# Normalising the even groups' expert results between the tiles of the following run

## The chip, the cores and the metric

The kernel runs on one core of one Trainium2 chip. The metric is the device time in microseconds; a run's figure is the median of its executions. Operations belong to five engines: TensorE (PE, its weight load PEld), VectorE (DVE), ScalarE (ACT), GpSimd (POOL) and SyncE (SP), each of which works through its own queue in order and meets the others through semaphores.

## The reference

A block of three residual steps on x of 8 x 512 tokens with 128 channels: half an expert layer, a mixer, half an expert layer.

```python
x = L0_attn_x
x = x + 0.5 * ffn(layernorm(x))          # expert layer
x = x + attn(layernorm(x))               # gated convolution and state scan
x = x + 0.5 * ffn(layernorm(x))          # the same expert layer
```

The expert layer (ffn) sends each token to the two of 8 experts with the largest logits. Each expert is a product 128 to 512, a gelu and a product 512 to 128; the two results are added with softmax shares, the layer's input is added, and the sum is normalised once more (mean, variance, eps 1e-12) before a weight and an offset of the channel are applied. This last normalisation is what the change moves.

## The kernel before, in words

**Groups and runs.** The 4096 tokens are two groups g = 0, 1 of 2048, 16 steps of 128 tokens each. The expert layer is worked through in runs r = 0 to 3: runs 0 and 1 are groups 0 and 1 in the first expert layer, runs 2 and 3 the same groups in the second. Between run 1 and run 2 stands the mixer.

**A run's tiles.** A run scatters each token's row twice into slots in DRAM, sorted by expert, and works through TILES = 23 tiles of 256 slots, each with one expert. For tile i SyncE loads the slots transposed (four tiles ahead), TensorE forms the hidden layer (`hidden`, 12 matmuls of 256 columns, into one of two z_ps), ScalarE applies the gelu and writes a half-precision copy of it (`gelu`, L639 and L643), VectorE forms the low half of the split (`split_hidden`, L1113), and TensorE, LAG = 2 tiles later, the result (`result`, 24 matmuls into one of two y_ps), which VectorE scales and biases into tile_y (`take_result`, L1122). SyncE stores it to slot_y. VectorE's order in step i is: split tile i, take the result of tile i - 2, then the extras of that step. gelu(n) waits until tile n - 2 is split, result(n) until tile n is split and the result of n - 2 taken.

**Gather and collection.** When all of a run's results are stored, GpSimd fetches them back for the group's tokens (`gather`, L514): four quads of four steps, in each 4 + 4 indirect DMAs, 32 in all, into `stage`. VectorE adds them with their shares onto xn (`collect_pick`, L1155), a quad in two picks of four instructions. For the even group (runs 0 and 2) this is done in the tile loop of the odd run that follows: from tile COLLECT_FROM = 6 on, every fourth tile waits for a quad's gather and takes its first pick, the next tile its second. So the waits stand at tiles 6, 10, 14 and 18. For the odd group it is done behind the loop.

**Normalisation.** `statistics` takes 16 bn_stats (`measure`, L939), then 19 small instructions on one value per step, most of which wait for the one before (L949 to L969), and publishes `stats_ready`. Of the 16 steps VectorE then normalises the first two quads (L973) and ScalarE, in `apply_norm` (L598), the other two. `combine` weighs the result (L1175) and adds it to resid (L1179). For the even group all of this stands behind the odd run's loop; it is followed, after run 1, by the mixer's own normalisation ("a", 0), the collection of group 1 and the mixer, and after run 3 by the collection of group 1 in two halves, each with its own normalisation and its store.

Of the kernel before, what the change touches and what calls it, by code (L numbers as in the profile page):

```python
# [31 lines left out]
GROUPS = 2  # L32
# [21 lines left out]
QUADS = STEPS // 4  # L54
# [10 lines left out]
def tile_at(n):  # L65

    return Tile(n=n, half=n % 2, half_laps=n // 2, slot=n % RING, slot_laps=n // RING)
# [8 lines left out]
def build(nc, x, projections, w2b_row, ssm_rows, same_channel, WrT_in, br, W1T_in, W1_last, W2T_in, vectors, out):  # L76
    ctx = ExitStack()
    with ctx:
# [231 lines left out]
        def norm_quads(key):  # L310

            at = norm_steps(key)
            quads = range(at.start // 4, at.stop // 4)
            cut = len(quads) // 2 if key in shared_norms else 0
            return quads[:cut], quads[cut:]
# [37 lines left out]
            return [(tile_at(r * TILES + i), owned[i]) for i in range(TILES - LAG, TILES)]  # L353

        SMALL_LOADS, REST_LOADS = 2, 4
        WEIGHT_PARTS = 8
        block = ctx.enter_context(nc.Block())

# [202 lines left out]
        def _(act):  # L561
# [26 lines left out]
                            seqs[:, 3, :, 0:m - 1], ACT.Copy)  # L588
                freed(ins, key)

            def apply_norm(key):

                n, kind, g = norms.index(key), key[0], key[1] % GROUPS
                src = xn if kind == "c" else resid
                act.wait_ge(stats_ready, n + 1)
                for quad in norm_quads(key)[1]:
                    for j in range(4 * quad, 4 * quad + 4):
                        ins = nc.scalar.activation(xn[:, g, j, :], src[:, g, j, :], ACT.Identity,  # L598
                                                   bias=shift[n % 2][:, j:j + 1], scale=rstd[n % 2][:, j:j + 1])
                    ins.then_inc(normed[1], 1)  # L600
# [33 lines left out]
            def gelu(tile):  # L634
                n, half = tile.n, tile.half
                act.wait_ge(z_ready, n + 1)
                if n >= 2:
                    act.wait_ge(h_ready, n - 1)
                nc.scalar.activation(hid[:, half], z_ps[half][:, :, :], ACT.Gelu, scale=INV1).then_inc(gelu_done, 1)  # L639
                if n >= RING:  # L640
                    act.wait_ge(y_ready, n + 1 - RING)
                act.wait_ge(gelu_done, n + 1)
                nc.scalar.activation(hid_hi[tile.slot], hid[:, half], ACT.Copy, scale=SH).then_inc(hi_ready, 1)  # L643

            def tiles(r):
                for i in range(TILES):
                    gelu(tile_at(r * TILES + i))

            def turn_mixer_rows(g):
                for k in range(QUADS):  # L650
# [34 lines left out]
            act.wait_ge(owner_ready, GROUPS)  # L685
            for g in range(GROUPS):
                tiles(g)
            apply_norm(("c", 0, 0))
            apply_norm(("a", 0))
            act.wait_ge(y_ready, GROUPS * TILES)  # L690
            turn_mixer_rows(0)
# [17 lines left out]
            act.wait_ge(owner_ready, RUNS)  # L709
            for g in range(GROUPS):  # L710
                tiles(GROUPS + g)
            for key in norms[-1 - len(HALVES):]:
                apply_norm(key)

        @block.tensor
# [202 lines left out]
        def _(dve):  # L918
# [12 lines left out]
                ins.then_inc(signal, 1)  # L931
                dve.wait_ge(signal, value)

            def measure(key):

                at, g = norm_steps(key), key[1] % GROUPS
                src = (xn if key[0] == "c" else resid)[:, g]
                for j in range(at.start, at.stop):
                    ins = nc.vector.bn_stats(st[:, j, :], src[:, j, :])  # L939
                settle(ins)  # L940

            def statistics(key, eps, measured=False):

                n, at, g = norms.index(key), norm_steps(key), key[1] % GROUPS
                src = (xn if key[0] == "c" else resid)[:, g]
                scale, offset = rstd[n % 2][:, at], shift[n % 2][:, at]
                if not measured:
                    measure(key)
                nc.vector.tensor_tensor(mean[:, at], st[:, at, 1], st[:, at, 4], ALU.add)  # L949
                nc.vector.tensor_tensor(t1[:, at], st[:, at, 1], st[:, at, 4], ALU.subtract)  # L950
                settle(nc.vector.scalar_tensor_tensor(var[:, at], st[:, at, 2], float(D * eps), st[:, at, 5],
                                                      ALU.add, ALU.add))
                nc.vector.tensor_scalar(mean[:, at], mean[:, at], 0.5, None, ALU.mult)
                settle(nc.vector.scalar_tensor_tensor(t1[:, at], t1[:, at], 0.25, t1[:, at], ALU.mult, ALU.mult))

                settle(nc.vector.scalar_tensor_tensor(var[:, at], var[:, at], 1.0 / D, t1[:, at], ALU.mult, ALU.add))
                if n >= 2:
                    wait_normed(dve, norms[n - 2])

                settle(nc.vector.tensor_scalar(t1[:, at].bitcast(I32), var[:, at].bitcast(I32), 1, None,  # L960
                                               ALU.arith_shift_right))
                nc.vector.tensor_scalar(var[:, at], var[:, at], -0.5, None, ALU.mult)
                settle(nc.vector.tensor_scalar(scale.bitcast(I32), t1[:, at].bitcast(I32), -1.0,
                                               float(0x5F3759DF), ALU.mult, ALU.add))
                for _ in range(3):
                    settle(nc.vector.tensor_tensor(t1[:, at], scale, scale, ALU.mult))
                    settle(nc.vector.tensor_tensor(t1[:, at], t1[:, at], var[:, at], ALU.mult))
                    settle(nc.vector.scalar_tensor_tensor(scale, t1[:, at], 1.5, scale, ALU.add, ALU.mult))
                publish(nc.vector.scalar_tensor_tensor(offset, mean[:, at], -1.0, scale, ALU.mult, ALU.mult),  # L969
                        stats_ready, n + 1)  # L970
                for quad in norm_quads(key)[0]:
                    for j in range(4 * quad, 4 * quad + 4):
                        ins = nc.vector.tensor_scalar(xn[:, g, j, :], src[:, j, :], rstd[n % 2][:, j:j + 1],  # L973
                                                      shift[n % 2][:, j:j + 1], ALU.mult, ALU.add)
                    ins.then_inc(normed[0], 1)
# [154 lines left out]
            def step(r):  # L1130

                def of_tile(i, tile, e, before):
                    split_hidden(tile)
                    if before is not None:
                        take_result(*before)
                    if r % GROUPS == 0 and 2 <= i < 2 + GROUPS * QUADS:
                        add_half_b(*divmod(i - 2, QUADS))
                    if r % GROUPS == 1 and i >= COLLECT_FROM:
                        quad, k = divmod(i - COLLECT_FROM, 4)
                        if quad < QUADS and k < 2:  # L1140
                            collect_pick(r - 1, quad, k)
                return of_tile

            COLLECT_FROM = 6

            def tiles(r):
                for tile, e in run_tiles(dve, r, step(r)):
# [119 lines left out]
            dve.sem_inc(proj_ready, 1)  # L1267
            for g in range(GROUPS):
                tiles(g)
            statistics(("c", 0, 0), LN_EPS_FFN)  # L1270
            combine(("c", 0, 0))
            statistics(("a", 0), LN_EPS_BLOCK)
            collect(1, range(0, 2))
# [22 lines left out]
            place(3)  # L1296
            for g in range(GROUPS):
                tiles(GROUPS + g)
            statistics(("c", 2, 0), LN_EPS_FFN)
            combine(("c", 2, 0))  # L1300
            dve.sem_inc(x_final, 1)
            for part in range(len(HALVES)):
# [36 lines left out]
```

## Time and profile before

| | |
|---|---|
| median of 3 runs | 593.96 us (590.44 to 595.22) |
| the profiled execution | 594.67 us, its span 592.9 us |
| granted TensorE clock, mean | 0.808 |
| busy: PE, DVE, ACT, POOL | 66%, 70%, 52%, 49% of the span |

The span runs from the first to the last instruction; the execution's own time has 1.8 us around it. Busy shares are means over stages with different limits. Runs 0 and 1 lie at about 100 to 228 us, the mixer with the routing of the second layer up to 400, runs 2 and 3 up to 532 us.

### The profile page before, as it was taken

How to read it: one execution, taken by the hardware profiler on the slowest of the kernel's cores; microseconds unless marked ns; L12 is line 12 of the kernel's file. 1: busy time of each engine (PE TensorE's matmuls, PEld its weight loads, DVE VectorE, ACT ScalarE, POOL GpSimd, SP SyncE). 2: the span in 40 equal slices, each digit the busy share in tenths (PEclk: the TensorE clock that was granted, in tenths of full speed). 3: DMA queues.
4: the chain of work that ended last, by engine and by line, in shares of the span. 5: the costliest groups of instructions: out<-in, count | busy, mean ns of one | idle time of the engine just before them, and what ended most of it. 6: DMA issues, size and time to landing. Idle time of an engine off the chain costs nothing.

```text
span 592.9 us, 12925 instructions
## 1 busy us (share of the span) xinstructions
PE 391.9 (66%) x4152; PEld 356.7 (60%) x4152; DVE 415.8 (70%) x1044; ACT 306.2 (52%) x391; POOL 291.4 (49%) x301
## 2 busy tenths in 40 slices
PE   0507006999899982196989899457999899970000
PEld 0506005999789971185858795446999799970000
DVE  5589881876568877937897882855866478779346
ACT  2304497888598862222442321307888688852011
POOL 1557577870077723772000057818770277607770
PEclk9755556999999998578888978558999999995555
DMA  8955714565446731120000011123654466622320
GB/s 301 396 139 139 221 49 106 136 149 104 92 121 148 147 79 54 49 54 23 2 1 2 0 37 50 45 49 85 149 149 110 102 126 143 145 69 77 93 84 36
DMA packets 104400, 60.20 MB, mean 102 GB/s; under 512 B 63121, under 2 KB 98962, under 8 KB 103442
## 3 DMA queue, kind: packets, MB, share of 16 engines
q1 hardware_dynamic: 95570, 36.27, 25.3%
q0 software_dynamic: 8192, 16.79, 10.5%
q10 hardware_dynamic: 576, 6.29, 2.5%
q8 instruction: 40, 0.66, 0.5%
q14 instruction: 22, 0.18, 0.1%
HBM read 18.40 MB, written 28.87 MB: 80 GB/s over the span
## 4 chain that ended last, share of the span: by engine, by line
PE 29%; DVE 13%; POOL 12%; issue 7%; DMA 3%; ACT 2%; DVEq 0%; ACTq 0%; POOLq 0%
POOL stage L514 12%; PE y_ps L783 3%; PE y_ps L785 3%; PE y_ps L787 3%; PE z_ps L766 3%; PE z_ps L767 3%; PE z_ps L768 3%; DVE st L939 2%; PE z_ps L735 2%; DMA stage<-slot_y,slots 2%; PE z_ps L720 1%; DMA slot_y<-tile_y 1%; PE aux_ps L815 1%; PE z_ps L855 1%; ACT hid L639 1%
## 5 line engine op out<-in xcount | busy, mean ns | idle before, releaser
L498 POOL DMA_INDIRECT slot_x<-halves,slots x128 | 141.2, 1103 | 134.6 <-DVE slots L1049 86.1
L514 POOL DMA_INDIRECT stage<-slot_y,slots x128 | 139.2, 1087 | 131.6 <-issue 74.5
L639 ACT ACTIVATE hid<-z_ps,scales 128x1024 f32<-128x1024 f32 x92 | 102.3, 1112 | 36.0 <-PE z_ps L768 31.1
L1113 DVE SCALAR_TENSOR_TENSOR split_buf<-hid,scales,split_buf 128x1024 f16<-128x1024 f32 x46 | 59.2, 1286 | 43.2 <-ACT split_buf L643 42.1
L1113 DVE SCALAR_TENSOR_TENSOR turned<-hid,scales,turned 128x1024 f16<-128x1024 f32 x46 | 59.1, 1285 | 32.8 <-ACT turned L643 30.7
L766 PE MATMUL z_ps<-tile_x,W1T 128*128 128x256 f16 x184 | 51.5, 280 | 29.2 <-DMA tile_x<-slot_x 26.3
L783 PE MATMUL y_ps<-W2T,turned 128*128 x368 | 65.3, 221 | 6.1 <-DVE tile_y L1122 4.8
L783 PE MATMUL y_ps<-W2T,split_buf 128*128 x368 | 64.3, 219 | 4.1 <-DVE tile_y L1122 2.5
L787 PE MATMUL y_ps<-W2T,turned 128*128 x368 | 64.8, 221 | 0.0
L785 PE MATMUL y_ps<-W2T,turned 128*128 x368 | 64.8, 220 | 0.0
L787 PE MATMUL y_ps<-W2T,split_buf 128*128 x368 | 64.0, 219 | 0.0
L785 PE MATMUL y_ps<-W2T,split_buf 128*128 x368 | 64.0, 219 | 0.0
L643 ACT ACTIVATE split_buf<-hid,scales 128x1024 f16<-128x1024 f32 x46 | 52.8, 1148 | 4.1
L643 ACT ACTIVATE turned<-hid,scales 128x1024 f16<-128x1024 f32 x46 | 52.8, 1148 | 4.1
L598 ACT ACTIVATE xn<-resid,shift,rstd 128x128 f32<-128x128 f32 x56 | 22.2, 480 | 60.9 <-DVE shift L969 60.9
L1155 DVE SCALAR_TENSOR_TENSOR xn<-stage,share,xn 128x128 f32<-128x128 f32 x128 | 36.4, 347 | 22.5 <-DMA stage<-slot_y,slots 21.9
L768 PE MATMUL z_ps<-tile_x,W1T 128*128 128x256 f16 x184 | 51.7, 281 | 0.0
L767 PE MATMUL z_ps<-tile_x,W1T 128*128 128x256 f16 x184 | 51.6, 280 | 0.0
L598 ACT ACTIVATE xn<-xn,shift,rstd 128x128 f32<-128x128 f32 x40 | 15.9, 480 | 68.0 <-DVE shift L969 68.0
L1122 DVE SCALAR_TENSOR_TENSOR tile_y<-y_ps,scales,vec 128x256 f32<-128x256 f32 x92 | 43.6, 478 | 8.9 <-DMA slot_y<-tile_y 8.7
L720 PE MATMUL aux_ps<-ident,xn 128*128 128x128 f32 x40 | 9.2, 396 | 54.6 <-issue 23.1
L783 PEld LDWEIGHTS y_ps<-W2T,turned 128*128 128x128 f16 x368 | 36.3, 99 | 8.6 <-issue 7.9
(205 smaller groups left out, 1027.0 us busy)
## 6 DMA issues: line engine op xcount, KB each, us to landing
slot_y<-tile_y SPq DMA_DIRECT2D x92, 128.0 KB
slot_x<-tile_y SPq DMA_DIRECT2D x2, 2944.0 KB, 22.0
resid<-in_x SPq DMA_DIRECT2D x2, 1024.0 KB, 6.0
stage<-in_W1T ACTq DMA_DIRECT2D x1, 2048.0 KB, 10.1
stage<-in_W2T ACTq DMA_DIRECT2D x1, 2048.0 KB, 18.3
slot_x<-halves,slots POOLq DMA_INDIRECT x128, 2.2
stage<-slot_y,slots POOLq DMA_INDIRECT x128, 2.5
T<-in_W_last ACTq DMA_DIRECT2D x1, 1024.0 KB, 12.3
```

The source lines that it names most:

```text
L498: pool.indirect_dma_start(out=slot_x[g], in_=halves[:, g, j, :], in_offset=None, out_offset=bass.IndirectOffsetOnAxis(ap=slots[:, g, k, j: ...
L514: pool.indirect_dma_start(out=stage[:, g, k, j, :], out_offset=None, in_=slot_y[g], in_offset=bass.IndirectOffsetOnAxis(ap=slots[:, g, k, ...
L639: nc.scalar.activation(hid[:, half], z_ps[half][:, :, :], ACT.Gelu, scale=INV1).then_inc(gelu_done, 1)
L643: nc.scalar.activation(hid_hi[tile.slot], hid[:, half], ACT.Copy, scale=SH).then_inc(hi_ready, 1)
L766: nc.tensor.matmul(z, w_hi, x_hi, start=True, stop=False)
L767: nc.tensor.matmul(z, w_hi, x_lo, start=False, stop=False)
L768: ins = nc.tensor.matmul(z, w_lo, x_hi, start=False, stop=True)
L783: nc.tensor.matmul(y, hid_hi[tile.slot][:, c, at], w_hi, start=(c == 0 and s == 0), stop=False, skip_group_check=True)
L785: nc.tensor.matmul(y, hid_hi[tile.slot][:, c, at], w_lo, start=False, stop=False, skip_group_check=True)
L787: ins = nc.tensor.matmul(y, hid_lo[tile.slot][:, c, at], w_hi, start=False, stop=(c == FC - 1), skip_group_check=True)
L1113: nc.vector.scalar_tensor_tensor(hid_lo[tile.slot], hid[:, half], SH, hid_hi[tile.slot], ALU.mult, ALU.subtract).then_inc(h_ready, 1)
L1122: nc.vector.scalar_tensor_tensor(tile_y[:, half], y_ps[half][:, 0:2 * D].rearrange("p (s d) -> p s d", s=2), INVY, bias, ALU.mult, ALU.add ...
```

## The change

The bn_stats of the even group are taken a quad at a time in the odd run's loop, two tiles after the quad's first pick. At tile NORM_FROM = 20 VectorE runs the 19 small instructions (`find_norm`), and at tiles 21 and 22 it normalises its two quads, one each; ScalarE normalises its two quads behind the gelu of the same tiles. To make room for this in the 23 tiles, COLLECT_FROM goes from 6 to 4, so the picks and the waits for the gather stand at tiles 4, 8, 12 and 16, the bn_stats at 6, 10, 14 and 18. Behind the loops the calls fall away. `combine` stays where it was. The same holds for runs 1 and 3.

```diff
+        NORM_FROM = TILES - 3
...
-            def apply_norm(key):
+            def apply_norm(key, quads=None):
...
-                for quad in norm_quads(key)[1]:
+                for quad in norm_quads(key)[1] if quads is None else quads:
...
                 for i in range(TILES):
                     gelu(tile_at(r * TILES + i))
+                    if r % GROUPS == 1 and i > NORM_FROM:
+                        key, at = ("c", r - 1, 0), i - NORM_FROM - 1
+                        apply_norm(key, norm_quads(key)[1][at:at + 1])
...
-            apply_norm(("c", 0, 0))
...
-            for key in norms[-1 - len(HALVES):]:
+            for key in norms[-len(HALVES):]:
                 apply_norm(key)
...
                     if r % GROUPS == 1 and i >= COLLECT_FROM:
                         quad, k = divmod(i - COLLECT_FROM, 4)
+                        key = ("c", r - 1, 0)
                         if quad < QUADS and k < 2:
                             collect_pick(r - 1, quad, k)
+                        elif quad < QUADS and k == 2:
+                            measure(key, slice(4 * quad, 4 * quad + 4))
+                        elif i == NORM_FROM:
+                            find_norm(key, LN_EPS_FFN)
+                        elif i > NORM_FROM:
+                            at = i - NORM_FROM - 1
+                            apply_norm(key, norm_quads(key)[0][at:at + 1])
                 return of_tile
 
-            COLLECT_FROM = 6
+            COLLECT_FROM = 4
...
-            statistics(("c", 0, 0), LN_EPS_FFN)
...
-            statistics(("c", 2, 0), LN_EPS_FFN)
```

The rest splits VectorE's `statistics` into `measure`, `find_norm` and `apply_norm`, which it calls one after the other where it is still used.

## Rows read from the trace of the kernel before

**Rows 1.** Page, part 4: the chain that ended last, shares of the span by engine.
```profile
PE 29%; DVE 13%; POOL 12%; issue 7%; DMA 3%; ACT 2%; DVEq 0%; ACTq 0%; POOLq 0%
```

**Rows 2.** Chain in order of time: start us, duration us, what.
```profile
210.43 4.85 DMA stage<-slot_y,slots
...
270.52 2.53 DMA stage<-slot_y,slots
```

**Rows 3.** Timeline of VectorE, run 1: start, duration, operation [idle before <-releaser].
```profile
174.39 0.48 DVE L1122 SCALAR_TENSOR_TENSOR tile_y<-y_ps,scales,vec 128x256 f32<-128x256 f32 x1
...
175.84 1.28 DVE L1113 SCALAR_TENSOR_TENSOR split_buf<-hid,scales,split_buf 128x1024 f16<-128x1024 f32 x1 [0.97 <-ACT split_buf L643]
...
178.49 1.28 DVE L1113 SCALAR_TENSOR_TENSOR split_buf<-hid,scales,split_buf 128x1024 f16<-128x1024 f32 x1 [0.97 <-ACT split_buf L643]
...
202.04 1.17 DVE L1155 SCALAR_TENSOR_TENSOR xn<-stage,share,xn 128x128 f32<-128x128 f32 x4 [0.39 <-DMA stage<-slot_y,slots]
...
215.30 1.14 DVE L1155 SCALAR_TENSOR_TENSOR xn<-stage,share,xn 128x128 f32<-128x128 f32 x4 [3.22 <-DMA stage<-slot_y,slots]
```

**Rows 4.** Timeline of GpSimd, gathers beside and behind run 1.
```profile
164.18 1.69 POOL L514 DMA_INDIRECT stage<-slot_y,slots  x1 [30.97 <-DMA slot_y<-tile_y]
...
175.61 0.94 POOL L514 DMA_INDIRECT stage<-slot_y,slots  x1 [0.30 <-issue]
...
210.43 0.94 POOL L514 DMA_INDIRECT stage<-slot_y,slots  x1 [0.31 <-issue]
...
230.53 0.94 POOL L514 DMA_INDIRECT stage<-slot_y,slots  x1 [19.16 <-issue]
...
240.68 1.91 POOL L514 DMA_INDIRECT stage<-slot_y,slots  x1 [0.30 <-issue]
...
270.52 0.98 POOL L514 DMA_INDIRECT stage<-slot_y,slots  x1 [0.30 <-issue]
```

**Rows 5.** Timeline of VectorE, end of run 1 and behind it.
```profile
219.24 1.28 DVE L1113 SCALAR_TENSOR_TENSOR turned<-hid,scales,turned 128x1024 f16<-128x1024 f32 x1
...
223.58 1.28 DVE L1113 SCALAR_TENSOR_TENSOR split_buf<-hid,scales,split_buf 128x1024 f16<-128x1024 f32 x1 [1.08 <-ACT split_buf L643]
...
227.50 0.48 DVE L1122 SCALAR_TENSOR_TENSOR tile_y<-y_ps,scales,vec 128x256 f32<-128x256 f32 x1 [1.84 <-DMA slot_y<-tile_y]
...
227.90 3.18 DVE L939 BATCH_NORM_STATS2 st<-xn 128x6 f32<-128x128 f32 x16
...
231.11 0.19 DVE L949 TENSOR_TENSOR mean<-st 128x16 f32<-128x16 f32 x1
...
234.84 2.14 DVE L973 TENSOR_SCALAR xn<-xn,rstd,shift 128x128 f32<-128x128 f32 x8
```

**Rows 6.** Timeline of ScalarE, last tile of run 1 and behind it.
```profile
222.40 1.15 ACT L643 ACTIVATE split_buf<-hid,scales 128x1024 f16<-128x1024 f32 x1
...
234.84 3.19 ACT L598 ACTIVATE xn<-xn,shift,rstd 128x128 f32<-128x128 f32 x8 [11.29 <-DVE shift L969]
```

**Rows 7.** Timeline of VectorE, run 3.
```profile
519.65 1.14 DVE L1155 SCALAR_TENSOR_TENSOR xn<-stage,share,xn 128x128 f32<-128x128 f32 x4 [0.43 <-DMA stage<-slot_y,slots]
...
532.07 0.48 DVE L1122 SCALAR_TENSOR_TENSOR tile_y<-y_ps,scales,vec 128x256 f32<-128x256 f32 x1 [1.86 <-DMA slot_y<-tile_y]
```

**Rows 8.** Timeline of VectorE behind the odd runs.
```profile
239.48 2.29 DVE L1179 TENSOR_TENSOR resid<-resid,xn 128x2048 f32<-128x2048 f32 x1
...
273.14 2.31 DVE L1155 SCALAR_TENSOR_TENSOR xn<-stage,share,xn 128x128 f32<-128x128 f32 x8 [1.28 <-DMA stage<-slot_y,slots]
...
557.66 2.31 DVE L1155 SCALAR_TENSOR_TENSOR xn<-stage,share,xn 128x128 f32<-128x128 f32 x8 [8.82 <-DMA stage<-slot_y,slots]
...
578.75 2.31 DVE L1155 SCALAR_TENSOR_TENSOR xn<-stage,share,xn 128x128 f32<-128x128 f32 x8 [7.55 <-DMA stage<-slot_y,slots]
```

**Rows 9.** Windows: us, busy of PE, PEld, DVE, ACT, POOL, clock, DMA share, GB/s.
```profile
216.00:222.00 6.00, 4.13 (x56) 3.56 (x55) 5.93 (x11) 3.23 (x4) 0.00 (x0) 1.00 0.10 29
228.00:236.00 8.00, 0.00 (x0) 0.00 (x0) 7.45 (x40) 1.16 (x3) 4.24 (x5) 0.72 0.17 45
```

More of the change, by code:

```diff
@@ L932, in publish, with measure @@
                 dve.wait_ge(signal, value)
-            def measure(key):
-                at, g = norm_steps(key), key[1] % GROUPS
+            def measure(key, at=None):
+                at, g = at or norm_steps(key), key[1] % GROUPS
                 src = (xn if key[0] == "c" else resid)[:, g]
@@ L940, in measure, with statistics, find_norm @@
                 settle(ins)
-            def statistics(key, eps, measured=False):
-                n, at, g = norms.index(key), norm_steps(key), key[1] % GROUPS
-                src = (xn if key[0] == "c" else resid)[:, g]
+            def statistics(key, eps):
+                measure(key)
+                find_norm(key, eps)
+                apply_norm(key, norm_quads(key)[0])
+            def find_norm(key, eps):
+                n, at = norms.index(key), norm_steps(key)
                 scale, offset = rstd[n % 2][:, at], shift[n % 2][:, at]
-                if not measured:
-                    measure(key)
                 nc.vector.tensor_tensor(mean[:, at], st[:, at, 1], st[:, at, 4], ALU.add)
@@ L970, in statistics, with apply_norm @@
                         stats_ready, n + 1)
-                for quad in norm_quads(key)[0]:
+            def apply_norm(key, quads):
+                n, g = norms.index(key), key[1] % GROUPS
+                src = (xn if key[0] == "c" else resid)[:, g]
+                for quad in quads:
                     for j in range(4 * quad, 4 * quad + 4):
```

## The prediction

> **What bounds the kernel now.** I read the chain of waits first, then VectorE's and GpSimd's timelines around the two stretches that the diff touches, then ScalarE's, and last the clock. The page's chain gives 12% of the span to GpSimd [rows 1], though GpSimd computes nothing there: these are the gathers. A gather is 32 indirect DMAs, four quads of eight, issued one behind the other. The reader is to see two things in rows 2 to 4. First, the gather behind run 1 issues from 230.53 to 270.52 us, 39.99/31 = 1.29 us apart with little beside it, and its last DMA lands 2.53 us after its issue began; the chain runs through all of it. Second, the gather of the even group, which is issued beside the tiles of the odd run, is slower: it issues from 164.18 to 210.43 us, 46.25 us instead of 39.99, and its last quad lands 4.85 us after its last issue, at 215.30 us. There the chain enters the tile loop, because VectorE stands 3.22 us in it waiting for that quad [rows 2, 3].
>
> The tile loop itself takes 2.65 us a tile (178.49 - 175.84), in which VectorE is idle for 0.97 [rows 3]. That gap is the room into which the change puts its pieces. Four tiles take 10.6 us, eight issues of the gather 10.3 us at the clean pace and 8 x 46.25/31 = 11.9 us at the pace beside the loop: so the loop is the faster of the two, and it meets the gather's data where its own place in the code tells it to wait.
>
> What stands behind the runs is covered. After run 1 VectorE still waits 1.28 us for the last quad of the next gather, after run 3 it waits 8.82 and 7.55 us for its halves [rows 8].
>
> **The change, part by part.** The profiled execution took 594.67 us with a span of 592.9; the median of the three runs is 593.96, 0.7 less. The sum is a difference, and I put it on the median.
>
> (1) Removed behind the runs: 16 bn_stats (227.90 to 231.11, 3.2 us), the 19 small instructions from the mean to the shift (231.11 to 234.84, 3.73 us) and the normalisation of 8 steps, with ScalarE doing the other 8 beside it (234.84 to about 237.0, 2.2 us) [rows 5, 6]: 9.2 us of VectorE in each of two places. None of it is on the path that sets the end, because VectorE waits for the gather afterwards in both places [rows 8], and shortening a queue that already waits only lengthens the wait. Worth 0. The one thing that it could give back is at GpSimd: its issue at 240.68 took 1.91 us instead of 0.94 beside a residual addition of 2.29 us [rows 4, 8]. That addition stays, and will again stand close to the start of the gather, so I take 0; the bound is a gain of 1 us per run.
>
> (2) The waits for the quads move two tiles forward (COLLECT_FROM 6 to 4): tiles 4, 8, 12, 16 instead of 6, 10, 14, 18. GpSimd's queue isn't touched, and its gather starts when the even run is stored, so the landings stay where they are while the waits come 5.3 us earlier. At tile 4 VectorE arrives at 174.39 + 0.48 = 174.87 us; the eighth issue stands at 175.61, and with the clean 2.53 us the quad lands at about 178.1 [rows 2 to 4]: a stall of 3.2 us where there was none. Behind VectorE's wait are queued the splitting of the next tile and the taking of results, and TensorE and ScalarE wait for these. For the next quads the loop needs about 10 us from one wait to the next (before: 202.04 to 215.30 - 3.22 = 212.08), the gather 11.9, so each is met late again. Only the last one counts in the end: it lands at 215.30 as before, but six tiles are then still to be split instead of four. That is 2 x 2.65 = 5.3 us, in each run.
>
> (3) The bn_stats at tiles 6, 10, 14 and 18 take a quarter of 3.18 us, 0.8, each [rows 5]. Three of them stand ahead of a wait that is late anyway. At tile 18 the backlog behind the wait is being worked off (as between 219.24 and 223.58, two tile numbers higher), and before the split at 223.58 there is 1.08 us idle [rows 5]: covered, 0. Without that cover it is 0.8 us.
>
> (4) At tile 20 the small instructions, 3.73 us, stand on VectorE between two splits, with 0.97 us of room. By the rows of before, moved by two tile numbers: tile 20 is split where tile 22 was, 223.58 to 224.8, the result of tile 18 is taken until 225.2, and the statistics end at 225.2 + 3.73 = 228.9 us. Now comes the added wait: ScalarE's share for tile 21 stands in its queue ahead of the gelu of tile 22, and waits for the statistics. Four activations take 3.19/2 = 1.6 us [rows 6], so the gelu starts at 230.5, the copy behind it (1.2 us each) ends at 232.9, and only then can tile 22 be split. VectorE meanwhile splits 21, takes 19 and normalises four steps (2.14/2 = 1.1 us), until 231.7. Tile 22 is split at 232.95 instead of the 228.9 (223.58 + 5.3) of two tiles more alone: 4.1 us. From that split to the last taking it was 227.50 - 223.58 = 3.92 us [rows 5], because of the store that must land first; VectorE's second piece of normalising (1.1 us) fits into it. The last taking starts at 236.9 instead of 227.50: +9.4 us.
>
> (5) The gather of the odd group starts 3.0 us after the start of that last taking (230.53 - 227.50), was already at its clean pace, and everything behind it follows: the +9.4 us goes through to the end.
>
> (6) Run 3 is the same code. There the last quad is met only 0.43 us late, at 519.65, and the last taking starts 12.42 us later, at 532.07 [rows 7]; run 1 had 12.20. With six tiles instead of four behind the same landing, and with (4): +9.4 us again, within 0.2.
>
> Sum: 2 x (5.3 + 4.1) = 18.8 us; 593.96 + 18.8 = **612.8 us**.
>
> The open term is when the last quad lands, since the gather's pace beside a loop that stands still more often isn't in the trace. From below: if the gather is stretched less, the landing can come earlier until the loop's own pace is the limit, 3.2 us (212.08 against 215.30) per run. From above: it could be stretched more; the 6.25 us over the clean 39.99 could be half as much again, 3 us per run. I take 0, since the loop beside it has the same operations per tile. The cost of (4) is between 0 (hidden) and 4.1.
>
> The trace shows the small instructions at some 0.2 us apiece, one waiting for the other [rows 5]. The Trainium skill, Perfetto Trace Analysis (Optimizing Scalar/DVE Operations), says that where VectorE isn't saturated but causes bubbles on others, breaking up instructions may let work finish sooner. That speaks for this change, and by it the sum would be 593.96 less up to 18.4; the rows speak against it, since the gap of 0.97 us takes 0.8 but not 3.73.
>
> **The rivals.**
> (A) The gather catches up. VectorE's splits beside the gather read two inputs from SBUF, and the issue at 240.68 beside such an operation was twice as long [rows 4, 8]. While VectorE waits it disturbs nothing, so the landing moves forward by up to 3.2 us per run: 593.96 + 2 x (9.4 - 3.2) = 606.4. For it: 46.25 against 39.99 us. Against it: the loop makes up for each wait with a backlog at a closer pace. The Trainium skill, SBUF — State Buffer (Who interferes with whom), has the rule: a VectorE instruction with two SBUF inputs holds an interface that a GpSimd instruction reading SBUF needs. The 1.91 us of that issue agree with it.
> (B) Not slower. It decides at tile 16: if the last quad lands by the time the undisturbed loop is there, about 206.6 us (212.08 - 2 x 2.65), all waits vanish, the stall of before with them, and the 4.1 us of (4) is all that is added. The stall of before cost the loop 2.7 us (tile 22 was split at 223.58, undisturbed it would be 178.49 + 16 x 2.65 = 220.9). That is 593.96 - 2.7 + 4.1 + 4.1 = 599.5, or 591.3 if (4) is hidden too. It needs 206.6 - 2.53 - 164.18 = 39.9 us for the gather, the clean pace from the first issue on, while its first issue took 1.69 us in tiles that the change leaves alone.
> (C) Faster: the 9.2 us removed behind each run come back. That decides where the gather is no longer the last to arrive; VectorE's idle 1.28, 8.82 and 7.55 us say that it is. Even with all of it, 593.96 - 18.4 + 18.8 is no gain; it takes (B) as well, and would be 599.5 - 18.4 = 581.
> (D) The clock. Right behind the stall, in 216 to 222 us, TensorE was busy for 4.13 us of 6 and the granted clock stayed at 1.00, the 2.4 GHz level; in 228 to 236 us, with TensorE idle throughout, it was 0.72, on the way to 1.2 GHz [rows 9]. The stalls to come are 2 to 4 us. If it fell at the last quad of a run, six tiles at half pace cost 6 x 2.65 = 16 us per run: 629 for one run, 645 for both.
>
> **How the numbers follow.** Forecast 0.63, A 0.22, B 0.07, C 0.02, D 0.06. A difference under 1% is about what a measurement of this kernel can't tell from no change. Forecast, A and D are over 1% slower: 0.91; B is within 1% at its middle: 0.07; faster 0.02. The range: below, A with half of (4) hidden, 606.4 - 4 = about 603; above, half of the 2 x 3 us by which the landing could be later, 612.8 + 3, and something for the clock at the very end of a run: 618.
>
> **What would show it.** VectorE's idle time ahead of the collecting at L1155 in the odd runs: 3.6 and 0.4 us before, some 11 and 8 after. ScalarE's first normalisation in the loop with several us of waiting for the shift, and the gelu behind it late. Run 1's last taking near 237, and the gather behind it starting near 240 instead of 230.5, with its 40 us unchanged. VectorE's wait behind run 3, 8.82 us before, longer by about 9. I am wrong if quads 0 and 3 are met without a wait, or if the span behind the runs shrinks: then the gather isn't what sets it.

## The result and the profile after

The changed kernel took 610.29 us (median of ten runs, 605.10 to 618.12), the kernel before 595.08 us (ten runs, 590.44 to 598.40). The ratio, taken over the undisturbed executions of each kernel alone, is 1.0248, with a 95% interval of 1.0202 to 1.0294: 14.8 us slower, between 12.0 and 17.5. Forecast were 612.8 us and +18.8.

The profiled execution of the changed kernel took 615.06 us with a span of 613.3, above the median; its stretch with the mixer took 183.0 us, in a second profile of the same kernel 173.2. So totals come from the medians, and the profiles are compared stage by stage. The first view is that of the windows of the changed kernel, cut at the first split of a run and at the start of its last taking: the loop of run 1, the stretch up to run 2 with the mixer, the loop of run 3. Columns as in [rows 9].

```profile
166.13:235.90 69.77, 61.65 (x798) 56.34 (x796) 55.19 (x121) 52.58 (x52) 35.29 (x32) 0.95 0.50 109
...
235.90:418.88 182.98, 124.94 (x765) 109.55 (x766) 118.30 (x389) 48.41 (x100) 66.88 (x69) 0.71 0.10 30
...
483.57:552.91 69.34, 60.56 (x798) 56.01 (x796) 55.07 (x120) 52.55 (x52) 35.36 (x32) 0.96 0.49 108
```

The same cut through the kernel before (its last takings, at 227.50 and 532.07, stand in [rows 5, 7]):

```profile
163.72:227.50 63.78, 58.95 (x798) 54.69 (x796) 46.91 (x78) 49.50 (x44) 37.74 (x32) 1.00 0.51 120
...
470.98:532.07 61.09, 58.31 (x798) 54.78 (x796) 46.87 (x77) 49.47 (x44) 36.57 (x32) 1.00 0.57 123
```

With the change the loops are 6.0 and 8.3 us longer. The stretch between is 4.8 us longer here and the setup 2.5 us, but neither goes with the change: the stretch is 5.8 us shorter in the second pair of profiles (experiments 4 and 5), and the setup took 98.1 us in experiment 3, which has the change, and 101.5 in experiment 1, which has only its waits. The same windows of the changed kernel's second profile, then of the second one of the kernel before:

```profile
164.86:233.88 69.02, 60.01 (x798) 54.71 (x796) 55.22 (x120) 52.56 (x52) 35.42 (x32) 0.99 0.48 107
...
233.88:407.06 173.18, 115.48 (x768) 100.60 (x769) 118.37 (x388) 48.20 (x100) 69.31 (x69) 0.77 0.11 32
...
472.38:541.24 68.86, 59.39 (x798) 54.92 (x796) 55.31 (x120) 52.56 (x52) 35.76 (x32) 0.99 0.50 107
```

```profile
162.14:223.23 61.09, 58.31 (x798) 54.79 (x796) 46.78 (x78) 49.50 (x44) 36.58 (x32) 1.00 0.54 123
...
467.07:528.14 61.07, 58.31 (x798) 54.80 (x796) 46.69 (x77) 49.51 (x44) 36.57 (x32) 1.00 0.57 123
```

In microseconds, all four:

| profile | setup | run 0 | loop of run 1 | to run 2, with the mixer | run 2 | loop of run 3 | rest |
|---|---|---|---|---|---|---|---|
| before | 99.27 | 64.45 | 63.78 | 178.14 | 65.34 | 61.09 | 60.83 |
| before, second | 97.75 | 64.39 | 61.09 | 178.94 | 64.90 | 61.07 | 60.96 |
| changed | 101.77 | 64.36 | 69.77 | 182.98 | 64.69 | 69.34 | 60.39 |
| changed, second | 100.47 | 64.39 | 69.02 | 173.18 | 65.32 | 68.86 | 60.56 |

The reader is to see that the two odd loops are longer in both profiles of the changed kernel than in both of the kernel before: by 13.0 to 17.0 us together, around the measured 14.8. The setup is longer in both too, by 1.2 to 4.0 us, but it does not go with the change, as said. No other stage is. The other lesson stands in the second row: the kernel before had no wait in run 1 this time, and its loop took 61.09 us. The 3.22 us of [rows 3] on which the prediction built were not met again in it. VectorE's first pick of the last quad in run 1, and its last pick behind the run, in the second profile of the kernel before:

```profile
210.46 1.14 DVE L1155 SCALAR_TENSOR_TENSOR xn<-stage,share,xn 128x128 f32<-128x128 f32 x4
...
268.86 2.31 DVE L1155 SCALAR_TENSOR_TENSOR xn<-stage,share,xn 128x128 f32<-128x128 f32 x8 [1.42 <-DMA stage<-slot_y,slots]
```

No idle time stands in brackets ahead of the first: the quad was there. Ahead of the other, VectorE waits 1.42 us, as it waited 1.28 in [rows 8]. GpSimd's last issue of the even group's gather shows where the 3.22 us came from:

```profile
206.45 1.71 POOL L514 DMA_INDIRECT stage<-slot_y,slots  x1 [0.30 <-issue]
```

It comes 44.31 us after the first split here and 46.71 in the first profile (210.43 [rows 4] - 163.72). Of these 2.4 us, 1.0 is a later first issue (164.18 [rows 4], here 161.61) and 1.4 a slower pace. The rest is in the landing: 4.85 us from that issue in the first profile [rows 2], here no more than 4.01 (210.46 - 206.45).

**Inside the loop.** VectorE in run 1 of the changed kernel, from the first split on: the four waits for a quad, then the small instructions, the splits of tiles 21 and 22 with a piece of normalising between them, the last taking, and the residual addition behind the run. These answer to [rows 3, 5].

```profile
166.13 1.32 DVE L1124 SCALAR_TENSOR_TENSOR turned<-hid,scales,turned 128x1024 f16<-128x1024 f32 x1 [2.06 <-ACT turned L644]
...
180.50 1.15 DVE L1174 SCALAR_TENSOR_TENSOR xn<-stage,share,xn 128x128 f32<-128x128 f32 x4 [3.18 <-DMA stage<-slot_y,slots]
...
191.67 1.14 DVE L1174 SCALAR_TENSOR_TENSOR xn<-stage,share,xn 128x128 f32<-128x128 f32 x4 [0.36 <-DMA stage<-slot_y,slots]
...
202.41 1.14 DVE L1174 SCALAR_TENSOR_TENSOR xn<-stage,share,xn 128x128 f32<-128x128 f32 x4 [0.77 <-DMA stage<-slot_y,slots]
...
213.69 1.14 DVE L1174 SCALAR_TENSOR_TENSOR xn<-stage,share,xn 128x128 f32<-128x128 f32 x4 [1.02 <-DMA stage<-slot_y,slots]
...
223.58 0.17 DVE L955 TENSOR_TENSOR mean<-st 128x16 f32<-128x16 f32 x1
...
227.06 1.28 DVE L1124 SCALAR_TENSOR_TENSOR split_buf<-hid,scales,split_buf 128x1024 f16<-128x1024 f32 x1
...
228.66 1.10 DVE L984 TENSOR_SCALAR xn<-xn,rstd,shift 128x128 f32<-128x128 f32 x4
...
230.98 1.28 DVE L1124 SCALAR_TENSOR_TENSOR split_buf<-hid,scales,split_buf 128x1024 f16<-128x1024 f32 x1 [1.22 <-ACT split_buf L644]
...
235.90 0.48 DVE L1133 SCALAR_TENSOR_TENSOR tile_y<-y_ps,scales,vec 128x256 f32<-128x256 f32 x1 [1.82 <-PE y_ps L790]
...
238.68 2.29 DVE L1198 TENSOR_TENSOR resid<-resid,xn 128x2048 f32<-128x2048 f32 x1
```

Waits: 3.18 us at tile 4, then 0.36, 0.77 and 1.02. The small instructions run from 223.58 to 227.06, 3.48 us, in which nothing of a tile is done on VectorE. Tile 22 is split 1.22 us late because its copy isn't there, and the last taking waits 1.82 us for TensorE, where before it waited 1.84 us for a store [rows 5]. ScalarE shows why the copy is late (answers to [rows 6]):

```profile
227.06 1.65 ACT L599 ACTIVATE xn<-xn,shift,rstd 128x128 f32<-128x128 f32 x4 [2.35 <-DVE shift L975]
...
228.61 1.09 ACT L640 ACTIVATE hid<-z_ps,scales 128x1024 f32<-128x1024 f32 x1
```

It stands 2.35 us until the statistics are out, normalises for 1.55 us, and only then starts the gelu of tile 22. That the last taking waits 1.82 us for TensorE is in part the clock's doing, in the windows of the same profile around these instructions:

```profile
227.00:230.00 3.00, 1.10 (x14) 1.01 (x15) 2.73 (x7) 2.85 (x6) 0.00 (x0) 0.94 0.13 35
...
230.00:232.00 2.00, 1.31 (x13) 1.04 (x10) 1.02 (x1) 2.00 (x4) 0.00 (x0) 0.50 0.09 21
```

TensorE waits for VectorE from about 226.3 to 228.9, and the granted clock goes from 1.00 to 0.94 and to 0.50, that is from 2.4 to 1.2 GHz. The last product then keeps TensorE busy until 235.6, 2.8 us, where it took 1.6 us in the kernel before. In the second profile it fell later (0.85 in the last 3 us). There the last taking waited 0.87 us for TensorE and followed the split of tile 22 after 3.96 us instead of 4.92; that is enough for the 0.75 us between 69.77 and 69.02.

**Behind the loop.** GpSimd's first and last issues of the gathers beside and behind run 1 (answer to [rows 4]):

```profile
166.19 0.98 POOL L515 DMA_INDIRECT stage<-slot_y,slots  x1 [30.49 <-DMA slot_y<-tile_y]
...
210.00 0.94 POOL L515 DMA_INDIRECT stage<-slot_y,slots  x1 [0.30 <-issue]
...
238.93 2.86 POOL L515 DMA_INDIRECT stage<-slot_y,slots  x1 [27.99 <-issue]
...
279.56 0.94 POOL L515 DMA_INDIRECT stage<-slot_y,slots  x1 [0.30 <-issue]
```

The gather of the odd group starts 3.0 us after the last taking began, as before, and takes 40.6 us. VectorE behind run 1 and in and behind run 3 (answers to [rows 7, 8]):

```profile
282.25 2.31 DVE L1174 SCALAR_TENSOR_TENSOR xn<-stage,share,xn 128x128 f32<-128x128 f32 x8 [7.83 <-DMA stage<-slot_y,slots]
...
530.59 1.14 DVE L1174 SCALAR_TENSOR_TENSOR xn<-stage,share,xn 128x128 f32<-128x128 f32 x4 [0.44 <-DMA stage<-slot_y,slots]
...
552.91 0.48 DVE L1133 SCALAR_TENSOR_TENSOR tile_y<-y_ps,scales,vec 128x256 f32<-128x256 f32 x1 [1.75 <-PE y_ps L790]
...
569.12 2.35 DVE L1174 SCALAR_TENSOR_TENSOR xn<-stage,share,xn 128x128 f32<-128x128 f32 x8 [11.13 <-DMA stage<-slot_y,slots]
...
579.29 2.31 DVE L1174 SCALAR_TENSOR_TENSOR xn<-stage,share,xn 128x128 f32<-128x128 f32 x8 [7.83 <-DMA stage<-slot_y,slots]
```

The last two are the first and the second quad behind run 3. In the kernel before, the second is the 8.82 us of [rows 8], and the first is this one:

```profile
546.52 2.31 DVE L1155 SCALAR_TENSOR_TENSOR xn<-stage,share,xn 128x128 f32<-128x128 f32 x8 [0.16 <-DMA stage<-slot_y,slots]
```

Ahead of the last quad behind run 1 VectorE now waits 7.83 us where it waited 1.28. Behind run 3 it waits 11.13 us for the first quad where it waited 0.16, and 7.83 for the second where it waited 8.82: the work that was taken from there left idle time, and no shorter span. From the last taking of run 1 to that quad it is 46.35 us; before, 45.64.

### The profile page after: what moved, and what is told of

Read it like the earlier page. It is cut to its first block and busy times, and to the rows that moved or that the text cites. A ratio compares the mean times of both kernels' runs of the same rounds, so it can differ in the third digit from the quotient of the medians.

```text
span 613.3 us, 12939 instructions
## 1 busy us (share of the span) xinstructions
PE 401.4 (65%) x4152; PEld 364.2 (59%) x4152; DVE 415.3 (68%) x1044; ACT 306.1 (50%) x391; POOL 284.2 (46%) x301
## 5 line engine op out<-in xcount | busy, mean ns | idle before, releaser
L515 POOL DMA_INDIRECT stage<-slot_y,slots x128 | 135.7, 1060 | 149.4 <-issue 93.4
L499 POOL DMA_INDIRECT slot_x<-halves,slots x128 | 137.6, 1075 | 144.3 <-DVE slots L1060 106.3
L786 PE MATMUL y_ps<-W2T,split_buf 128*128 x368 | 66.2, 222 | 9.5 <-DVE tile_y L1133 7.9
L790 PE MATMUL y_ps<-W2T,split_buf 128*128 x368 | 65.8, 222 | 0.0
L788 PE MATMUL y_ps<-W2T,split_buf 128*128 x368 | 65.7, 222 | 0.0
L786 PEld LDWEIGHTS y_ps<-W2T,split_buf 128*128 128x128 f16 x368 | 36.5, 99 | 12.2 <-issue 11.6
```

What stands on the lines that cost most here:

```text
L499: pool.indirect_dma_start(out=slot_x[g], in_=halves[:, g, j, :], in_offset=None, out_offset=bass.IndirectOffsetOnAxis(ap=slots[:, g, k, j: ...
L515: pool.indirect_dma_start(out=stage[:, g, k, j, :], out_offset=None, in_=slot_y[g], in_offset=bass.IndirectOffsetOnAxis(ap=slots[:, g, k, ...
L786: nc.tensor.matmul(y, hid_hi[tile.slot][:, c, at], w_hi, start=(c == 0 and s == 0), stop=False, skip_group_check=True)
L788: nc.tensor.matmul(y, hid_hi[tile.slot][:, c, at], w_lo, start=False, stop=False, skip_group_check=True)
L790: ins = nc.tensor.matmul(y, hid_lo[tile.slot][:, c, at], w_hi, start=False, stop=(c == FC - 1), skip_group_check=True)
```

## The experiments

Times are medians with the ratio to runs of the kernel before on the same chip. "Loops" are the loops of runs 1 and 3 in the run's profile, cut as above. The edits of experiments 2, 3 and 7 are against the changed kernel, the others against the kernel before.

| run | us | ratio (95%) | loops |
|---|---|---|---|
| 1 waits moved, nothing else | 604.00 | 1.0121 (1.0053 to 1.0189) | 65.87, 65.43 |
| 2 pieces in the loop, waits as before | 601.48 | 1.0094 (1.0052 to 1.0137) | 64.51, 64.18 |
| 3 ScalarE's piece behind the last gelu | 609.46 | 1.0183 (1.0109 to 1.0257) | 68.38, 68.12 |
| 4 changed kernel again | 610.75 | 1.0260 (1.0209 to 1.0312) | 69.02, 68.86 |
| 5 kernel before again, one execution | 590.81 | | 61.09, 61.07 |
| 6 waits two tiles later | 595.03 | 1.0032 (0.9989 to 1.0075) | 61.30, 61.29 |
| 7 more small instructions in the loop | 618.89 | 1.0443 (1.0376 to 1.0509) | 72.86, 72.68 |
| 8 later waits, third result buffer | 594.59 | 1.0036 (0.9990 to 1.0082) | 61.07, 61.07 |
| 9 less work behind the runs | 595.44 | 1.0029 (1.0001 to 1.0057) | 61.08, 61.09 |
| 10 more work behind the runs | 596.84 | 1.0037 (1.0006 to 1.0068) | 61.08, 61.08 |

**1. The waits alone.**

```diff
-            COLLECT_FROM = 6
+            COLLECT_FROM = 4
```

> The kernel before with COLLECT_FROM 4 instead of 6 and nothing else: the waits and picks two tiles earlier, statistics and normalisation behind the run as before. Theory (the waits cost by themselves): six tiles instead of four behind the last landing, 5.3 us per run, less the earlier landing that the changed kernel's trace shows (4.0 us in run 1, 1.7 in run 3): about +1.3 and +3.6 us, 600 us. If the landing doesn't move, 5.3 us each, 605.7 us. Rival (only the pieces of the normalisation cost, the waits are free): 595 us, no change.

Its loops are 4.8 and 4.4 us longer than the 61.08 of the kernel before without a wait; by the ratio it is 7.2 us in all. The rival falls: the waits are not free. VectorE in run 1, the picks that wait and the last taking:

```profile
180.01 1.18 DVE L1155 SCALAR_TENSOR_TENSOR xn<-stage,share,xn 128x128 f32<-128x128 f32 x4 [2.91 <-DMA stage<-slot_y,slots]
...
191.21 1.14 DVE L1155 SCALAR_TENSOR_TENSOR xn<-stage,share,xn 128x128 f32<-128x128 f32 x4 [0.76 <-DMA stage<-slot_y,slots]
...
203.33 1.14 DVE L1155 SCALAR_TENSOR_TENSOR xn<-stage,share,xn 128x128 f32<-128x128 f32 x4 [2.14 <-issue]
...
214.21 1.14 DVE L1155 SCALAR_TENSOR_TENSOR xn<-stage,share,xn 128x128 f32<-128x128 f32 x4 [0.60 <-DMA stage<-slot_y,slots]
...
231.82 0.48 DVE L1122 SCALAR_TENSOR_TENSOR tile_y<-y_ps,scales,vec 128x256 f32<-128x256 f32 x1 [1.84 <-DMA slot_y<-tile_y]
```

The wait at tile 4 is 2.91 us, the last is 0.60. The last quad is picked 48.3 us after the first split (165.95). In the second profile of the kernel before VectorE came to it at 48.3 us too (210.46 - 162.14) and didn't wait. GpSimd's last issue comes 43.73 us after the first split in run 1 and 44.79 in run 3, in the second profile of the kernel before 44.31 and 44.34. So no earlier landing by the moved waits shows; the theory's first figures compared with the one execution in which it was late.

**2. The pieces alone.**

```diff
-        NORM_FROM = TILES - 3
+        NORM_FROM = TILES - 2
...
-            COLLECT_FROM = 4
+            COLLECT_FROM = 6
```

with both quads of either engine at tile 22. ScalarE's stand behind the last gelu, so that no gelu waits for the statistics here.

> The pieces of the normalisation in the loop, but the waits where they were in the kernel before (COLLECT_FROM 6): bn_stats at tiles 8, 12, 16, 20, the small instructions at tile 21, both of VectorE's quads and both of ScalarE's at tile 22 behind its gelu. Theory (the pieces cost by themselves): tile 22 is split some 2.5 to 3.4 us later in each run, and a slower clock may add 1 us: +6 to +8 us, about 602 us. Rival (only the waits cost; taking 9.2 us from behind each run is then a gain): 595 us or less.

No pick waits in this profile. The start of the small instructions, the split of tile 22 and the last taking:

```profile
220.86 0.18 DVE L955 TENSOR_TENSOR mean<-st 128x16 f32<-128x16 f32 x1
...
224.35 1.28 DVE L1124 SCALAR_TENSOR_TENSOR split_buf<-hid,scales,split_buf 128x1024 f16<-128x1024 f32 x1
...
229.19 0.48 DVE L1133 SCALAR_TENSOR_TENSOR tile_y<-y_ps,scales,vec 128x256 f32<-128x256 f32 x1 [0.72 <-PE y_ps L790]
```

3.49 us from the first small instruction to the split behind it. The loops are 3.4 and 3.1 us longer than 61.08 (run 3's last two takings stand in one line of the view, 0.87 us from 540.22, so the last begins at 540.61), the whole 5.6 us by the ratio. The rival, no loss, falls. In run 1 a part is the clock: granted were 0.50 from 226 to 228 us, and the last taking came 4.84 us after the split of tile 22; in run 3 it was 1.00 to the end and 4.0 us. Both parts of the change cost by themselves, and together they come near the whole: 4.8 + 3.4 and 4.4 + 3.1 against 7.9 to 8.7 and 7.8 to 8.3 in the changed kernel's two profiles.

**3. ScalarE's wait.**

```diff
                     gelu(tile_at(r * TILES + i))
-                    if r % GROUPS == 1 and i > NORM_FROM:
-                        key, at = ("c", r - 1, 0), i - NORM_FROM - 1
-                        apply_norm(key, norm_quads(key)[1][at:at + 1])
+                if r % GROUPS == 1:
+                    apply_norm(("c", r - 1, 0))
```

> The changed kernel with ScalarE's two quads both behind the gelu of tile 22, so that this gelu no longer waits for the statistics. Theory (the added wait on ScalarE costs): VectorE's 1.22 us of waiting for the copy of tile 22 vanishes in each run, so -1.2 us each, 607.9 us. Rival (the small instructions on VectorE alone hold the last tiles): 610.3 us, as the changed kernel.

The gelu of tile 22 no longer waits, and ScalarE normalises behind its copy:

```profile
222.37 1.11 ACT L640 ACTIVATE hid<-z_ps,scales 128x1024 f32<-128x1024 f32 x1 [0.29 <-PE z_ps L770]
...
224.63 3.17 ACT L599 ACTIVATE xn<-xn,shift,rstd 128x128 f32<-128x128 f32 x8
```

The loops are 0.6 and 0.7 us shorter than in the second profile of the changed kernel, 1.4 and 1.2 than in the first. The times can't tell the two kernels apart (1.0183 and 1.0260, with intervals that overlap). So by the profiles the wait costs 0.6 to 1.4 us per run, the larger figures against the profile whose clock fell earlier; the theory had 1.2. What is left against experiment 1, which has the earlier waits alone, is 2.5 and 2.7 us. The block of 3.48 us less the gap of 0.97 [rows 3] would be 2.5, an estimate: no run has the small instructions without the bn_stats and the normalising.

**4 and 5. Both kernels again.**

> The changed kernel once more, for a second profile beside the others on one chip. Theory: 610 us; in the profile the stages outside the odd runs' loops (setup, mixer, the end) take what they took before, 99.3, 172 and 60.4 us, and the loops of runs 1 and 3 6 and 8 us more than before. Rival (part of the difference lies in the mixer, 3.5 us longer in the first profile of the changed kernel): the mixer is again 3 us or more longer.

> The kernel before once more, for a second profile. Theory: the loop of run 1 (first split to last taking) took 63.8 us in the first profile because of one wait of 3.22 us for the last quad; whether this wait is the rule or belongs to that execution is open. If it is the rule, 63.8 and 61.1 us for runs 1 and 3 again; if it isn't, 61.1 us in both. The stretch from the last taking of run 1 to the first split of run 2 (178.1 us, with the mixer) may come out some us longer or shorter, as it did among the runs so far (173 to 183 us).

Their stages are in the table above: the longer mixer wasn't repeated, the wait in run 1 wasn't either.

**6. The waits later.**

```diff
-            COLLECT_FROM = 6
+            COLLECT_FROM = 8
```

> The kernel before with COLLECT_FROM 8 instead of 6: the waits two tiles later, at tiles 8, 12, 16, 20; statistics and normalisation behind the run. Theory (the loop pays when it meets the gather, and the work behind the run is covered): no wait is left in the odd runs' loops, 61 us each; so 595.2 less what the kernel before still waits, 0 to 3 us: 592.5 to 595 us. Rival (later picks push VectorE's work into the end of the loop and behind it, where it costs): 597 us or more.

No pick waits, the loops take 61.30 and 61.29 us, and the time is the same within its interval. Tile 6 was late enough already: moving the waits forward costs, moving them back gains nothing that shows. GpSimd's last issue comes 42.35 us after the first split here, about 2 us earlier than with the waits at tile 6, and nothing waits for it.

**7. The same instructions more, in the loop.**

```diff
-                for _ in range(3):
+                for _ in range(9 if key in (("c", 0, 0), ("c", 2, 0)) else 3):
```

> The changed kernel with nine Newton rounds instead of three for the even groups' statistics in the loop: 18 more small instructions at tile 20, at 0.207 us each 3.7 us per run, so the work that is disputed is doubled. The output is the same to rounding. Theory (at tile 20 they stand on the path one for one): +7.5 us on the changed kernel, 618 us. Rival (the end of the loop is set by the last quad's landing and the stores, the small instructions are half hidden): +4 us or less, 614 us.

The first small instruction, the splits of tiles 21 and 22, and the last taking in run 1:

```profile
221.47 0.18 DVE L955 TENSOR_TENSOR mean<-st 128x16 f32<-128x16 f32 x1
...
228.73 1.28 DVE L1124 SCALAR_TENSOR_TENSOR split_buf<-hid,scales,split_buf 128x1024 f16<-128x1024 f32 x1
...
232.64 1.28 DVE L1124 SCALAR_TENSOR_TENSOR split_buf<-hid,scales,split_buf 128x1024 f16<-128x1024 f32 x1 [1.22 <-ACT split_buf L644]
...
237.49 0.48 DVE L1133 SCALAR_TENSOR_TENSOR tile_y<-y_ps,scales,vec 128x256 f32<-128x256 f32 x1 [1.74 <-PE y_ps L790]
```

The block is 7.26 us instead of 3.48, and the loops are longer by 3.1 to 3.8 us in run 1 and 3.3 to 3.8 in run 3, against the two profiles of the changed kernel, for 3.78 us of added instructions: close to one for one. The rival falls. By the ratio it is 26.3 us slower than the kernel before (22.3 to 30.3); the loops hold 23.4 of it.

**8. A version that might have beaten both.** The waits at tile 8 and a third result buffer (three small buffers share other tiles' space to make room).

```diff
-        tile_y = sb("tile_y", [P, 2, 2, D])
+        tile_y = sb("tile_y", [P, 3, 2, D])
...
-                if n >= 2:
-                    dve.wait_ge(tile_out[half], tile.half_laps * 16)
+                if n >= 3:
+                    dve.wait_ge(tile_out[n % 3], n // 3 * 16)
```

> A version that may beat both: the waits two tiles later (COLLECT_FROM 8) with the normalisation behind the run, and three result buffers tile_y instead of two, so that the last taking of a run no longer waits 1.84 us for the store two tiles back. Theory (the gather behind an odd run starts when its last result is stored, and everything follows from there): 1.2 us per odd run, as TensorE's last product then ends last, with up to 3 us from the waits: 590 to 593 us. Rival (the store's own landing is what counts, and a closer pace of stores only lengthens it): as with the later waits alone, 592.5 to 595 us.

It doesn't. The wait for the store is gone, and TensorE's last product has taken its place at almost the same time. The first pick of the last quad and the last taking in run 1:

```profile
215.78 1.13 DVE L1155 SCALAR_TENSOR_TENSOR xn<-stage,share,xn 128x128 f32<-128x128 f32 x4
...
223.39 0.48 DVE L1122 SCALAR_TENSOR_TENSOR tile_y<-y_ps,scales,vec 128x256 f32<-128x256 f32 x1 [1.60 <-PE y_ps L787]
```

**9. Less work behind the runs.**

```diff
-                if not measured:
+                cut = key in (("c", 0, 0), ("c", 2, 0))
+                if not measured and not cut:
                     measure(key)
...
-                for _ in range(3):
+                for _ in range(0 if cut else 3):
```

> The kernel before with part of the computation left out: behind runs 1 and 3 the even groups' statistics do without the 16 bn_stats and the three Newton rounds (they reuse old statistics), 5.1 us less of VectorE behind each run. Theory (that work is covered by the gather of the odd group): no change, 593.5 to 595 us; from run 1's last taking to the last quad of group 1 45.6 us as before, from run 3's last taking to the end 60.8 us as before. Rival (work behind the run sets the end, so that taking it away is worth its length): -5.1 us each, 584 us.

No gain: 1.0029, if anything slower, where the rival had 5.1 us less per run. VectorE's residual addition behind run 1 and its pick of the last quad, and GpSimd's issue beside the addition:

```profile
230.01 2.29 DVE L1180 TENSOR_TENSOR resid<-resid,xn 128x2048 f32<-128x2048 f32 x1
...
270.00 2.32 DVE L1156 SCALAR_TENSOR_TENSOR xn<-stage,share,xn 128x128 f32<-128x128 f32 x8 [6.41 <-DMA stage<-slot_y,slots]
```

```profile
231.09 2.02 POOL L514 DMA_INDIRECT stage<-slot_y,slots  x1 [0.30 <-issue]
```

The wait for the last quad has grown to 6.41 us. From the last taking (223.29) it is 46.7 us to that quad, not 45.6, and from run 3's last taking to the end 61.8, not 60.8. The earlier addition meets the gather's first issues, and the gather takes 41.02 us instead of 39.99.

**10. More work behind the runs.** The edit of experiment 7, in the kernel before.

> The kernel before with nine Newton rounds instead of three in the even groups' statistics behind runs 1 and 3: the same 18 small instructions more as were added at tile 20 of the changed kernel, 3.7 us per run, but behind the loop. The output is the same to rounding. Theory (covered by the gather): run 3 no change, 60.8 us from its last taking to the end; run 1 has 1.28 us of cover at the last quad, so up to 2.4 us more: 594 to 597 us in all, against +7.1 us for the same instructions in the loop. Rival (they cost the same behind the run as in it): +7 us, 601 us.

2.2 us by the ratio (0.4 to 4.0), where the same instructions in the loop cost 7 by its loops, and the rival had 7 here too; the end takes 60.88 us, as before. Behind run 1 the cover is used up, and the last two quads are picked back to back, without a wait:

```profile
268.06 4.67 DVE L1155 SCALAR_TENSOR_TENSOR xn<-stage,share,xn 128x128 f32<-128x128 f32 x16
```

## Why the prediction held, and where it was off

**(1) Nothing comes back from behind the runs:** shown by experiments 9 and 10. The bound for GpSimd was looked for as a gain and came as a loss: the residual addition now falls on the gather's first issue, which took 2.86 us instead of 0.94, and the stretch to the last quad is 0.7 us longer.

**(2) The waits, 5.3 us per run:** measured 4.8 and 4.4 alone. Its first wait was right to a tenth (3.2 forecast, 3.18, and the pick 14.4 us after the first split, as forecast). The step that failed is "the landings stay where they are", with the last one taken from a single execution. The late quad of [rows 3] was not the rule, so the loop before is 61.1 us and not 63.8, and in the changed kernel the last quad was picked 47.6 us after the first split, not the 51.6 forecast. The two errors offset each other in the sum, which is luck: in run 1 of the first profiles the difference is 6.0 us and not 9.4, against the second profile of before 7.9 to 8.7. The waits are 5.3 and 5.0 us in all instead of 11 and 8: the first wait puts the loop back by most of what the later ones would have been.

**(3) The bn_stats are covered**, argued from the trace and not tested: they ran in 0.86 us, and ahead of the second split behind the last four VectorE was idle for only 0.17 us. No run measured them by themselves; in experiment 2 they are part of the 3.1 to 3.4 us.

**(4) The small instructions and ScalarE's wait, 4.1 us:** the mechanism was right, with every link of the chain in the trace, but the size somewhat too large. On top of experiment 1 the pieces cost 3.2 to 3.9 us per run in the changed kernel's two profiles. In experiment 2, without ScalarE's wait, they cost 3.4 and 3.1 us. Experiment 7 shows added instructions at close to one for one, experiment 3 the wait at 0.6 to 1.4 us.

**(5) The gather behind the run follows:** 3.0 us after the last taking, and 40.6 us long.

**(6) Run 3:** 9.4 forecast, 8.3 and 7.8 measured.

The difference was forecast 4.0 us too high, and the time only 2.5, because the three executions on which the sum was put had a median 1.1 us below that of the ten: luck again. Two of the signs were met otherwise than forecast. Run 1's last taking came at 235.90, near the 237, but 2.5 us of that are the longer setup. The wait of 8.82 us behind run 3 was to grow by about 9 and became 7.83; the idle time came ahead of the quad before it, 11.13 us.

Of the rivals, A described a landing moved forward by the loop's waits; in the second profile of before the quad was there 48.3 us after the first split without them. GpSimd's last issue comes 43.9 to 44.3 us after the first split in the changed kernel's profiles and 44.3 to 44.4 in those of the kernel before, run 1 of the first one aside, so at most half a microsecond is left of A's 3.2. B needed the last quad to be there without a wait, and VectorE still waited 1.02 and 0.44 us for it in the first profile. C falls with experiments 9 and 10. The clock of D fell, but only behind the small instructions, with two products left. It cost 1.0 us per run in the first profile (4.92 and 4.84 us from the last split to the last taking, 3.92 before) and next to nothing in the second (3.96 and 3.97); the granted clock was 1.00 in the loops up to there, the quads' waits included. By the Trainium skill, Perfetto Trace Analysis (Optimizing Scalar/DVE Operations), breaking up instructions of a VectorE that isn't saturated but causes bubbles on other engines may let work be completed sooner. The trace shows no such gain here: one piece of 3.5 us was too long for a gap of 0.97 us, and the place for it was paid with earlier waits.

Open is why the gather of run 1 was issued and landed over 3 us later in one execution of the kernel before than in the other.

## What to carry to other kernels

Before work is moved out of a place, ask whether the engine waits there for something else: idle time ahead of the next instruction there, for something that does not depend on the work, says that nothing is to be had. Work moved into a loop has two prices, what it displaces (here the waits for a gather) and the longest piece against the gap in one turn. And a wait that one profile shows needs a second profile before a sum is built on it.

## What the runs showed of the hardware

An indirect DMA's issue on GpSimd that meets a VectorE addition of two SBUF inputs ends 0.8 us after the addition does: 240.68 + 1.91 against 239.48 + 2.29 before [rows 4, 8], 238.93 + 2.86 against 238.68 + 2.29 in the changed kernel, 231.09 + 2.02 against 230.01 + 2.29 in experiment 9. That is 0.82, 0.82 and 0.81 us. The Trainium skill, SBUF — State Buffer (Who interferes with whom), says that a VectorE instruction with two SBUF inputs contends with a GpSimd instruction that reads SBUF. The three issues agree with it.

The stretch from run 1 to run 2 took 173.2 to 183.3 us over the ten runs' profiles and the first two, whatever the edit. In the changed kernel's two profiles its granted clock was 0.71 at 183.0 us and 0.77 at 173.2.
